# Row norms moved out of two stages of their own: into zones, with routing fed by sums

**Trace summary.** One profiled execution on the slowest core, in us unless ns is written; L12 is line 12 of the kernel. 1 busy time (PEld: TensorE's weight loads), 2 busy tenths in 40 slices (PEclk: granted clock), 3 DMA queues, 4 the chain that ended last, 5 costly groups with the idle time before them and its releaser, 6 DMA issues. The chain is left out here.

```text
span 1723.1 us, 43799 instructions
## 1 busy us (share of the span) xinstructions
PE 1448.0 (84%) x14174; PEld 1033.6 (60%) x14175; DVE 1283.4 (74%) x2859; ACT 919.7 (53%) x1393; POOL 366.5 (21%) x532
## 2 busy tenths in 40 slices
PE   0023999999699999999999994389999979799797
PEld 0011788888456666666666652178888844499543
DVE  0788777877477777777777766967887879588696
ACT  0112444444266666666666663234444449677597
POOL 5033000000121121111211102400000048522386
PEclk9999999999699999999999996589999989899899
DMA  8000000000000000000000000000000000000011
GB/s 205 8 0 0 1 0 0 0 0 0 1 2 2 0 0 0 0 0 0 0 0 0 2 2 1 0 1 0 0 0 0 0 1 0 1 1 0 1 43 55
DMA packets 20569, 14.14 MB, mean 8 GB/s; under 512 B 7296, under 2 KB 16416, under 8 KB 20512
## 3 DMA queue, kind: packets, MB, share of 16 engines
q1 hardware_dynamic: 16008, 13.14, 2.8%
q10 hardware_dynamic: 3192, 0.15, 0.2%
q0 software_dynamic: 1312, 0.09, 0.1%
HBM read 9.18 MB, written 4.19 MB: 8 GB/s over the span
## 5 line engine op out<-in xcount | busy, mean ns | idle before, releaser
L1217 DVE TENSOR_REDUCE neg_max<-splat_fill_ps 128x2 f16<-128x512 f32 x512 | 334.8, 692 | 112.2 <-PE splat_fill_ps L1004 108.1
L1144 ACT ACTIVATE splat_probs<-splat_ring 128x1024 f32<-128x1024 f32 x256 | 248.1, 1021 | 97.8 <-PE splat_ring L1031 97.8
L814 ACT ACTIVATE zones_a_hidden<-zones_a_hidden_ps,gelu_scale 128x1024 f32<-128x1024 f32 x96 | 107.0, 1115 | 130.2 <-PE zones_a_hidden_ps L764 130.2
L814 ACT ACTIVATE zones_b_hidden<-zones_b_hidden_ps,gelu_scale 128x1024 f32<-128x1024 f32 x96 | 107.0, 1115 | 129.8 <-PE zones_b_hidden_ps L764 129.8
L1031 PE MATMUL splat_ring<-splat_queries,splat_keys 32*128 32x256 f32 x2048 | 152.5, 392 | 4.1 <-ACT splat_probs L1144 3.2
L1004 PE MATMUL splat_fill_ps<-splat_keys,splat_queries 32*128 32x256 bf16 x1024 | 146.0, 279 | 6.1 <-DVE neg_max L1217 3.2
L1045 PE MATMUL splat_mixed_ps<-splat_probs,values 128*32 128x256 f32 x2048 | 137.0, 385 | 0.4 <-ACT splat_probs L1144 0.4
L1290 POOL TENSOR_TENSOR splat_square<-splat_linear 128x512 f32<-128x512 f32 x32 | 33.3, 1042 | 449.8 <-ACT splat_linear L1158 449.8
L845 DVE SCALAR_TENSOR_TENSOR zones_b_hid_lo<-zones_b_hidden,unit_scale,zones_b_hid_hi 128x1024 f16<-128x1024 f32 x96 | 123.3, 1284 | 3.4
L845 DVE SCALAR_TENSOR_TENSOR zones_a_hid_lo<-zones_a_hidden,unit_scale,zones_a_hid_hi 128x1024 f16<-128x1024 f32 x96 | 123.3, 1284 | 3.4
L762 PE MATMUL zones_a_hidden_ps<-norm_hi,wa_hi 128*128 (+1 forms) x384 | 105.8, 276 | 3.3 <-issue 3.2
(11 more groups left out here) (341 smaller groups left out, 3385.3 us busy)
## 6 DMA issues: line engine op xcount, KB each, us to landing
out<-x_res SPq DMA_DIRECT2D x16, 256.0 KB, 2.3
stage_a<-L_ffn_Wa SPq DMA_DIRECT2D x1, 2048.0 KB
qkv_rows<-L_attn_qkv_w SPq DMA_DIRECT2D x1, 192.0 KB
attn_w<-L_attn_W SPq DMA_DIRECT2D x1, 192.0 KB
deltas<-L_attn_splat_deltas ACTq DMA_DIRECT2D x6, 0.5 KB
log_scales<-L_attn_splat_log_scales POOLq DMA_DIRECT2D x6, 0.5 KB, 6.3
centers<-L_attn_splat_centers SPq DMA_DIRECT2D x6, 0.5 KB
log_amps<-ttn_splat_log_amplitudes SPq DMA_DIRECT2D x6, 0.5 KB
```

The lines of the kernel that those rows point to most:

```text
L814: nc.scalar.activation(hidden[k][:, :, :], hidden_ps[k][:, :, :], ACT.Gelu_apprx_tanh, scale=s.gelu_scale[:, :]).then_inc(gelu_done, 1)
L1144: nc.scalar.activation(probs[u % PROB_BUFFERS][:, :, :, :].rearrange("p h k i -> p (h k) i"), ring[u % 2][:, :, :], ACT.Exp).then_inc(exp_ ...
L1217: nc.vector.tensor_reduce(s.neg_max[:, tile, t:t + 2, GROUP * g + SPLATS], fill_ps[f % 2][:, :, :], AX.X, ALU.max, negate=True).then_inc(m ...
```

**Timings so far.**

| | us |
|---|---|
| median of 3 executions | 1727.47 (1726.98 to 1727.72) |
| the profiled execution | 1725.12 |
| its span, first to last instruction | 1723.1 |
| TensorE busy | 1448.0 (84%) |
| VectorE busy | 1283.4 (74%) |
| ScalarE busy | 919.7 (53%) |
| GpSimd busy | 366.5 (21%) |

**Reference program.**

```python
x = x + 0.5 * _L0_ffn_ref(_layernorm(x, axis=-1), ...)   # zones, first use ("a")
x = x + _L0_attn_ref(_layernorm(x, axis=-1), ...)        # splat attention
x = x + 0.5 * _L0_ffn_ref(_layernorm(x, axis=-1), ...)   # zones, second use ("b")
...
```

```python
pooled = x.mean(axis=1)
h = jnp.tanh(pooled @ W1 + b1)
logits = h @ W2 + b2
...
z = jax.nn.gelu(x @ Wa[e]) @ Wb[e]
zone_outputs = zone_outputs + z * w[:, e, None, None]
...
return x + zone_outputs
```

**Patch.** Both `zone_norm` stages go. `norm_hi`, `norm_lo` and `pooled` for all samples go too.

Routing takes its means from sums. The sum over the tokens of (x - m) r is the sum of x r less the sum of m r, with m the mean and r = 1/sqrt(variance + eps) of a row. TensorE makes the first with each tile of `x_res` as weights and its column of `rstd` as the one moving column, and the second from `mean_rstd` and a matrix of minus ones. The first layer is applied to both and added in PSUM. The moments (m and r) of all rows are kept in `mean` and `rstd`: the first use makes them in `route` itself (`few=8`: four parts of 8 samples, class `Moments`); for the second use the splat slots make them, two samples behind, on VectorE (`ended.statistics`) and GpSimd (`ended.power`, `keep_moments`).

In zones GpSimd norms the rows two samples ahead by four operations: subtract the mean, multiply by r, halve, add the half to `x_res`. TensorE turns them in the first unit of a sample, ScalarE keeps the high half behind the third gelu, VectorE the low half behind the third split and ahead of the addition. These take two buffers each. `hidden_ps` goes from three buffers to two, which frees PSUM for `turned`. The slots -4 to 4 of splat are written out, where the loop began at 2. `settle` waits for 1 first where the value is in a register. Two constants are set in the loading stage.

```diff
+class Moments:
...
+    def statistics(self, dve, n):
+        rows = self.s.x_res[:, n * self.tiles:(n + 1) * self.tiles, :]
+        for t in range(self.tiles):
+            last = self.nc.vector.bn_stats(self.stats[n % 2][:, t, :], rows[:, t, :])
+        last.then_inc(self.stats_ready, 1)
+        dve.wait_ge(self.stats_ready, n + 1)
+        wait(dve, self.rstd_ready, n - 1)
+        for t in range(self.tiles):
+            last = self.nc.vector.bn_aggr(self.moments[n % 2][:, t, :], self.stats[n % 2][:, t, :])
...
+    def power(self, pool, n):
...
+        nc.gpsimd.tensor_copy(s.mean[:, columns], self.moments[n % 2][:, :, 0])
+        nc.gpsimd.tensor_tensor(self.shifted[:, :], self.moments[n % 2][:, :, 1],
...
+        nc.gpsimd.tensor_tensor(s.rstd[:, columns], self.shifted[:, :],
+                                s.minus_half[:, 0:1].to_broadcast([P, self.tiles]),
+                                ALU.pow).then_inc(self.rstd_ready, 1)
...
-def zone_norm(nc, s, stage):
...
 def route
...
-                nc.tensor.matmul(hidden_ps[:, :], s.router_w1[:, :], s.pooled[:, :],
-                                 start=True, stop=True).then_inc(hidden_in, 1)
+                for n in range(parts):
+                    if few:
+                        pe.wait_ge(moments.rstd_ready, n + 1)
+                    for b in range(n * SAMPLES // parts, (n + 1) * SAMPLES // parts):
+                        for t in range(TILES):
+                            row = TILES * b + t
+                            nc.tensor.matmul(pooled_ps[:, 0, b:b + 1], s.x_res[:, row, :], s.rstd[:, row:row + 1],
+                                             start=(t == 0), stop=(t == TILES - 1))
+                pe.wait_ge(products_ready, 1)
+                for t in range(TILES):
+                    last = nc.tensor.matmul(pooled_ps[:, 1, :], s.minus_ones[:, :],
+                                            mean_rstd[:, :].rearrange("p (b t) -> p t b", t=TILES)[:, t, :],
+                                            start=(t == 0), stop=(t == TILES - 1))
+                last.then_inc(pooled_in, 1)
+                pe.wait_ge(pooled_ready, 1)
+                for n in range(2):
+                    last = nc.tensor.matmul(hidden_ps[:, :], s.router_w1[:, :], pooled[:, n, :],
+                                            start=(n == 0), stop=(n == 1))
...
 def zones
...
+            @block.gpsimd
+            def _(pool):
+                def norm(b, parity):
+                    rows = tile_of(s.x_res, b)
+                    columns = bass.ds(b * TILES, TILES)
+                    settle(pool, norm_ready, b)
+                    nc.gpsimd.tensor_tensor(centered[:, :, :], rows,
+                                            s.mean[:, columns].unsqueeze(2).to_broadcast([P, TILES, P]),
+                                            ALU.subtract).then_inc(centered_ready, 1)
+                    settle(pool, centered_ready, b + 1)
+                    settle(pool, norm_turned, b - 1)
+                    nc.gpsimd.tensor_tensor(normed[parity][:, :, :], centered[:, :, :],
...
+                                            ALU.mult).then_inc(norm_ready, 1)
+                    pool.wait_ge(norm_ready, b + 1)
+                    wait(pool, x_ready, b)
+                    nc.gpsimd.tensor_tensor(half[:, :, :], normed[parity][:, :, :],
...
+                                            ALU.mult).then_inc(half_ready, 1)
+                    settle(pool, half_ready, b + 1)
+                    nc.gpsimd.tensor_tensor(rows, rows, half[:, :, :], ALU.add).then_inc(x_ready, 1)
...
+                def turn(b, parity):
+                    pe.wait_ge(norm_ready, b + 1)
+                    wait(pe, norm_parts, b - 1)
...
-                    wait(pe, gelu_done, u - TOP_K + 1)
+                    wait(pe, gelu_done, u - 1)
+                    if k == 0:
+                        pe.wait_ge(norm_parts, b + 1)
...
                         second_product(u, b, k, parity, chosen[k])
+                        if k == 0 and turns:
+                            turn(b + 2, parity)
                         if k == 1 and not is_first:
                             turn_back(b - 1, 1 - parity)
 
                 start_zones = zones_of(0)
+                turn(0, 0)
+                turn(1, 1)
...
+                    if turns:
+                        keep_high(b + 2, parity)
...
                     for k in range(TOP_K):
                         split_unit(TOP_K * b + k, b, k)
-                        if k == 2 and not is_first:
-                            add(b - 1, 1 - parity)
+                    if turns:
+                        keep_low(b + 2, parity)
+                    if not is_first:
+                        add(b - 1, 1 - parity)
...
 def splat_attention
...
                     if there(b, 4):
                         statistics(b + 4, after)
+                    if there(b, -2):
+                        settle(dve, added, b - 1)
+                        settle(dve, ended.ready, b - 1 - DEEP)
+                        ended.statistics(dve, b - 2, after)
                     if two:
                         maxima(b + 2, (3,))
...
                         apply(b + 3, at)
+                    if there(b, -2):
+                        ended.power(pool, b - 2, (at + 1) % DEEP)
+                        keep_moments(b - 2, (at + 1) % DEEP)
...
-        zone_norm(nc, s, "norm_a")
-        route(nc, s, "route_a")
+        route(nc, s, "route_a", few=8)
...
-        zone_norm(nc, s, "norm_b")
```

More of the change, by code:

```diff
@@ L585, in zone_norm, with route @@
+def route(nc, s, stage, few=0):
     with ExitStack() as ctx:
         sb, ps, sem = sb_maker(nc, ctx), ps_maker(nc, ctx), sem_maker(nc, ctx, stage)
[L587 to L642, removed]
-                    for parity in range(2):
-                        b = i + parity
-                        act.wait_ge(turned_ready, b + 1)
-                        nc.scalar.activation(s.norm_hi[:, bass.ds(b, 1), :], turned[parity][:, 0:TOKENS], ACT.Copy,
-                                             accum_out=s.pooled[:, bass.ds(b, 1)]).then_inc(high_ready, 1)
@@ L671, in route @@
+        moments = Moments(nc, s, ctx, stage, few) if few else None
+        parts = SAMPLES // few if few else 1
         MAX, SUM, TOP_SUM, INVERSE = range(4)
         with nc.Block() as block:
+            @block.gpsimd
+            def _(pool):
+                for n in range(parts if few else 0):
+                    moments.power(pool, n)
             @block.tensor
             def _(pe):
-                nc.tensor.matmul(hidden_ps[:, :], s.router_w1[:, :], s.pooled[:, :],
-                                 start=True, stop=True).then_inc(hidden_in, 1)
+                for n in range(parts):
[16 more added lines that the diff above has]
+                                            start=(n == 0), stop=(n == 1))
+                last.then_inc(hidden_in, 1)
@@ L703, in _ @@
             def _(dve):
+                for n in range(parts if few else 0):
+                    moments.statistics(dve, n)
+                if few:
+                    dve.wait_ge(moments.rstd_ready, parts)
+                nc.vector.tensor_tensor(mean_rstd[:, :], s.mean[:, :], s.rstd[:, :],
+                                        ALU.mult).then_inc(products_ready, 1)
                 link = Chain(dve, links)
@@ L787, in turn_back, with sample @@
                     last.then_inc(turned_ready, 1)
[L789 removed]
+                def sample(b, parity, is_first=False, is_last=False, turns=True):
                     chosen = zones_of(b)
@@ L884, in splat_attention @@
         norm = RowNorm(nc, s, ctx, stage, 1, DEEP)
+        ended = RowNorm(nc, s, ctx, stage + "_ended", 0, DEEP)
         normed, norm_ready = norm.out[0], norm.ready
@@ L929, in run @@
         def run(engine, slot):
-            for b in range(FIRST, LAST):
+            for b in range(FIRST, LOOP):
                 slot(b, b % DEEP)
-            with engine.Fori(LAST, SAMPLES - 6 - (DEEP - 1), DEEP) as i:
+            with engine.Fori(LOOP, SAMPLES - 6 - (DEEP - 1), DEEP) as i:
                 for n in range(DEEP):
-                    slot(i + n, (LAST + n) % DEEP)
+                    slot(i + n, (LOOP + n) % DEEP)
             for b in range(SAMPLES - 6, SAMPLES + LAST):
```

128 lines of the change are left out of this document (101 added, 27 removed).

**After the run.**

| | before | after |
|---|---|---|
| median | 1727.52 us (1726.98 to 1727.72) | 1672.58 us (1671.86 to 1673.87) |
| the profiled execution, its span | 1725.12, 1723.1 | 1673.87, 1672.1 |
| TensorE busy | 1448.0 | 1480.0 |
| VectorE busy | 1283.4 | 1242.2 |
| GpSimd busy | 366.5 | 585.5 |

The account below looks back on a forecast made before the run. The prediction took TensorE to bound zones and splat and VectorE the two norm stages, 139.7 us to win. Terms -30.5 - 37.9 + 20.6 = -47.8 gave 1680 us beside the median of 1727.47; range 1652 to 1708.

Parts of the forecast that it names:

- the likeliest case: Whole kernel: all parts of the change cost as priced, 47.8 us less, 1680 us beside the median; chance 0.50.
- the low clock: Routing's sums: TensorE stays at 1.2 GHz because it waits for VectorE ahead of the stream; 0.22 us a pass.
- First use: Routing's first use in place of the first norm stage: 38.8 us for 69.3, so -30.5.
- the sum: All parts added: -30.5 - 37.9 + 20.6 = -47.8 us.
- Second use: Routing's second use in place of the second norm stage: 32.5 us for 70.4, so -37.9.
- Zones: Both zones stages: two transposes add 0.22 us a sample, the start adds 3.7 a stage; together +20.6 us.
- GpSimd beside VectorE: Zones loop: GpSimd's four operations hold up VectorE some 0.4 us a sample, within its spare time; taken as 0.
- The sum's 0: Zones loop: GpSimd's holding up of VectorE adds nothing to a sample; 0.25 us a sample as the upper end.
- the sign named against it: Zones: hid_hi and hid_lo taking well over 0.75 and 1.28 us would show the forecast wrong.
- the 1.0 us that the prediction found to spare: Zones loop: VectorE has 1.0 us spare of the 8.32 us a sample, after its work and gaps.
- The rival built on it: Zones: hid_lo is held up too, VectorE and GpSimd need 8.57 us a sample; +15, 1695 us; chance 0.14 with dear passes.
- Splat slots: Splat: 0.9 us more statistics a slot goes into VectorE's 1.96 us wait for TensorE, costing 0; unhidden +27.

Follow-up runs that it names:

- e3: Changed kernel with the operands of routing's sums exchanged: 32 columns of 1/sigma and zeros as weights, the x tile moving with 128 columns; 1653.05 us.
- e9: Changed kernel with x tiles still as weights, but 32 columns of 1/sigma and zeros four times side by side, 128 moving columns; 1653.66 us.
- e7: Changed kernel without one of the two transposes that turn a sample's normed rows in the zones loop, for its time alone; 1668.15 us.
- e6: Changed kernel with four more GpSimd multiplications of 128x256 a sample in zones, into tiles nobody reads; 1715.03 us, 8.98 us a sample.
- e10: Changed kernel with two more GpSimd multiplications of 128x256 a sample in zones, into tiles nobody reads; 1680.24 us.
- e4: Changed kernel whose splat slots make no moments; routing's second use makes them itself in parts of 8 samples; 1679.92 us.

**Why the prediction was right.**

The forecast was the likeliest case, 1680 us. Its path and nearly all its sizes held. One of its reasons did not, that for the low clock, and the right price of a pass was to that extent luck. The result lies 7.4 us below it, well inside the range.

*First use.* Every part was priced a little dear: the first part's statistics took 4.46 us for 5.0, GpSimd's chain 3.44 for 3.9, the passes 27.26 for 28.2 (0.213 a pass for 0.22), the tail 1.42 for 1.7. That is 2.2 us of the 7.1 between the sum and the medians. The low clock was right, the reason given for it (TensorE waits ahead of the stream) was not the whole of it: e3 and e9 have the same wait ahead of theirs and left the low clock after 4 to 5 us. Why one or 32 moving columns stay at the low clock and 128 do not is open.

*Second use.* The splat's tail was 2.61 for 2.6; the passes and the tail were again 1.2 us less.

*Zones.* 0.22 us a sample as forecast, and e7 shows that it is the two transposes. The first product came 4.39 us into the stage for 4.8: the wait for GpSimd's sixth operation was 4.12 for 4.1, but the turn behind it held the product up by 0.27 only, for 0.7. In all +21.2 for +20.6.

*GpSimd beside VectorE.* The sum's 0 was right, but the sign named against it was not one: `hid_hi` and `hid_lo` are over 0.75 and 1.28 (0.82 and 1.37 on the mean of the first stage, up to 1.21 and 1.52), and this cost nothing. Per sample VectorE's busy time rose by 0.73 us (183.22 of 230 at 8.08 us a sample; now 172.68 of 200 at 8.30), of which 0.41 is the subtraction; the hold-up is the rest, 0.32, where the prediction had some 0.4 (by the lengths of the six splits of a sample in the loop it is 0.42, of which 0.1 overlaps the operation before). It is hidden in the 1.0 us that the prediction found to spare. By the Trainium skill (SBUF — State Buffer, Who interferes with whom) `hid_lo` would be held up by a GpSimd operation that began first, and the other way round. The trace agrees in which operation is longer, 1.52 for 1.28 and 1.48 for 0.61, but `hid_lo` lost only 0.24 us where the two overlap by 0.44. The rival built on it, 8.57 us a sample, failed: the two engines' operations do not stand end to end, and the sample is 8.30 us, TensorE's own work; e6 and e10 show it growing only when GpSimd has 2 to 4 operations more.

*Splat slots.* 0 was right, and for the reason given: the waits for the fills fell by the work's own price (e4).

*What the sum had not:* 2.2 us less in the loading stage, and 1.0 us each more in the splat's start and in the last stages. Of the 2.2 us 2.0 stand already where SyncE has issued the transfer of `qkv_rows` (31.44 us, before 33.47). The loading stage ends at 93.4 to 94.4 us in the seven profiled kernels from the changed one on that lack the 32 columns, at 95.1 to 95.9 in the five that set them to zero there, and at 96.0 before. The last stages' 331.6 us lie within the 330.2 to 331.9 of the runs, whose code there is the changed kernel's, and the splat's 612.1 within the 610.6 to 613.0 of the runs that leave it alone, so these two need no cause in the change. Why the issue took longer before stays open.

**What to carry to other kernels.**

What can be won from a stage whose TensorE waits for another engine is its whole length, less what takes its place: of 140 us here 68 came back in routing and 21 in zones. A piece of its work is free where another stage's bound is a different engine, and how free is read from all the waits of the engine that gets it (75.6 us in 26 splat slots, of which the change used 22). Look at the granted clock of a new TensorE stream before you count its passes: the same sums with the operands the other way round took 16 us for 27 in the second use. Where a wait at the start of a pipeline is shortened, follow each later product to its last input, or the gain comes back as a wait there.

**What was not expected of the hardware.**

TensorE streamed 128 float32 passes without a gap for 27 us at a granted clock of 0.50, with one moving column and with 32; with 128 it was at 1.00 after 4 us in the second use, with the same weights.

VectorE and GpSimd slow each other both ways, where the prediction had read VectorE's side alone from the row pair of before: GpSimd's 128x256 operations, 0.61 to 0.73 us alone, took 1.05 us on the mean of eight a sample (e6), and up to 1.6.
